# Loading the value weights as f32 on SyncE's queue and casting them on VectorE, in an eight-core attention and FFN block

## The chip, the cores and the metric

The kernel runs on all 8 cores of one Trainium2 chip. Each core handles one of 8 sequences with the same weights; no core talks to another. The metric is the device time in microseconds of the slowest core.

## What is computed

Cut to what matters, per sequence x of 2048 rows by 1024 columns:

```python
q = x @ w_q.T + b_q                 # 129 columns
k = x @ w_k.T + b_k                 # 129 columns
v = x @ w_v.T + b_v                 # 1024 columns
k_full, v_full = [k_0; k], [v_0; v] # one sink row in front
y = x + softmax(q @ k_full.T) @ v_full
x1 = layernorm(x + y)
W_eff = W + up_aux @ (lora_up @ (lora_down @ down_aux))
out = layernorm(x1 + x1 @ W_eff.T + b)
```

All inputs and the output are f32 in HBM. The kernel's matmuls on x, on the weights and on the probabilities take bf16.

## The kernel before, in words

Every engine has an instruction list written out by hand, and the engines meet at counting semaphores: `t` counts TensorE's stages, `v` VectorE's, `sc` ScalarE's, and each transfer adds 16 to a semaphore of its own. There is no planner; the order in each list is the order of the work.

The work has five stages on TensorE.

1. Projections of q and k. The transposed input xT (1024 x 2048) is loaded in 8 pieces of 128 rows (`XT`, bf16, 512 KB each as written), each with a small piece of wqkT in front of it. TensorE waits for piece c (`dgc[c]`), then runs four matmuls with it for q (L285). When all 8 pieces are in, it runs 32 matmuls for k (L294) and 32 more for the 129th column of both (L303).
2. Projection of v, 16 tiles of 128 rows, each 16 matmuls (L318). Before the first it waits for the value weights `wvb` (all 8 pieces, `dg3` at 128). VectorE adds the bias to each tile and writes `Vh` in bf16 (L524).
3. Row maxima of the scores, 16 tiles, TensorE against VectorE's reduce_max (L531, L534, L535).
4. Scores again, transposed, with exp on ScalarE into `PT`, and then probabilities times values, 16 tiles (L401 to L403), with the first layernorm on VectorE.
5. The effective weight, transposes of x1 (L442), and the FFN matmuls (L459) with the second layernorm.

Transfers. GpSimd's list issues the loads that change type on the way, f32 in HBM to bf16 in SBUF: 8 pairs of wqkT and xT (L221, L223), then the 8 pieces of wvT into `wvb` (L226), then k0m, k0e, v0r and a copy into `Ke2` (L228 to L232). They share one DMA queue (q0, software_dynamic). SyncE's list issues plain loads on another queue (q1, hardware_dynamic): the bias bvb (512 KB), bcols and idf (L243 to L245), and then it waits for VectorE's `V_PACKT` (L246), which comes in stage 4. `AR` is one SBUF area of 64 KB per partition that holds wqkb, wvb and XT in stages 1 and 2. `X1f` holds the biases in its first columns in those stages; its columns from 2048 on are first written in the layernorm of stage 4.

VectorE's list starts with memsets (L512 to L520), waits for the biases, and then for the first v tile.

Of the kernel before, what the change touches and what calls it, by code (L numbers as in the profile page):

```python
# [14 lines left out]
D = 1024  # L15
NT = 16
ND = 8
# [12 lines left out]
T_PACKT = 37  # L30
V_ONES = 1
V_VHONES = 2
V_VE0 = 2
V_SSINK = 19
V_M0 = 19
V_PACK = 36
V_PACKT = 37
SC_QM, SC_KM, SC_E2, SC_PSINK = 1, 2, 3, 4
T0B, SC0B = T_PACKT, SC_PSINK
TB = lambda tt: T0B + tt + 1  # L40
SCB = lambda tt: SC0B + tt + 1
T0C, V0C, SC0C = T0B + NT, V_PACKT, SC0B + NT
TC = lambda j: T0C + j + 1
# [72 lines left out]
def build_nc(debug=False):  # L116
    nc = bass.Bass("TRN2", target_bir_lowering=False)
# [5 lines left out]
    wvT_d = nc.dram_tensor("wvT", [D, D], F32, kind="ExternalInput")  # L123
# [19 lines left out]
    es = contextlib.ExitStack()  # L143
    sb = lambda name, shape, dt: es.enter_context(nc.sbuf_tensor(name, shape, dt))

    with es:
# [16 lines left out]
        X1f = sb("X1f", [128, NT * D], F32)  # L163
# [18 lines left out]
        v = es.enter_context(nc.semaphore("v"))  # L182
        sc = es.enter_context(nc.semaphore("sc"))
        gp = es.enter_context(nc.semaphore("gp"))
        dgc = [es.enter_context(nc.semaphore(f"dgc{i}")) for i in range(ND)]
        dg3 = es.enter_context(nc.semaphore("dg3"))
        dpk = es.enter_context(nc.semaphore("dpk"))
        dx = [es.enter_context(nc.semaphore(f"dx{i}")) for i in range(2)]
        dlp = es.enter_context(nc.semaphore("dlp"))

        AR = sb("AR", [128, 32768], BF16)
        wqkb = AR[:, 0:ND * 258]
        wvb = AR[:, 2064:2064 + ND * D]
# [23 lines left out]
        with nc.Block() as blk:  # L217
            @blk.gpsimd
            def _(g):
                for c in range(ND):  # L220
                    g.dma_start(wqkb[:, c * 258:(c + 1) * 258],  # L221
                                wqkT_d[c * 128:(c + 1) * 128, :]).then_inc(dgc[c], 16)
                    g.dma_start(XT[:, c * S:(c + 1) * S],  # L223
                                xT_d[c * 128:(c + 1) * 128, :]).then_inc(dgc[c], 16)
                for c in range(ND):
                    g.dma_start(wvb[:, c * D:(c + 1) * D],  # L226
                                wvT_d[c * 128:(c + 1) * 128, :]).then_inc(dg3, 16)
                g.dma_start(k0mb[:, :], k0m_d[:, :]).then_inc(dg, 16)  # L228
                g.dma_start(k0eb[:, :], k0e_d[:, :]).then_inc(dg, 16)
                g.wait_ge(v, V_ONES)  # L230
                g.dma_start(Vs[0:1, 0:D], v0r_d[:, :]).then_inc(dg, 16)
                g.dma_start(Ke2[1:2, :], PTsink[0:1, :]).then_inc(dg, 16)  # L232
                g.wait_ge(sc, SC_E2)
                g.dma_start(Ke2[0:1, :], Qe2[1:2, :]).then_inc(dg, 16)
                g.wait_ge(t, TB(NT - 1))
                g.dma_start(QmT[:, :], lpack_d[:, 0:2048]).then_inc(dlp, 16)
                g.dma_start(KmT[:, 0:64], lpack_d[:, 2048:2112]).then_inc(dlp, 16)
                g.dma_start(bbr, browp_d[:, :]).then_inc(dlp, 16)
                g.dma_start(onesS, onesp_d[:, :]).then_inc(dlp, 16)

            @blk.sync
            def _(sy):
                sy.dma_start(bvbs[:, :], bvb_d[:, :]).then_inc(dsy, 16)  # L243
                sy.dma_start(bcols[:, :], bcols_d[:, :]).then_inc(dsy, 16)
                sy.dma_start(idf[:, :], idf_d[:, :]).then_inc(dsy, 16)  # L245
                sy.wait_ge(v, V_PACKT)  # L246
                sy.dma_start(Qe2[1:2, :], packTf[0:16, :]).then_inc(dpk, 16)
                sy.dma_start(PTsink[0:1, :], packTf[16:32, :]).then_inc(dpk, 16)

                for j in range(NT):  # L250
                    if j >= 2:
                        sy.wait_ge(v, VC_Y(j - 2))
                    sy.dma_start(xs[j % 2][:, :],
                                 x_d[j * 128:(j + 1) * 128, :]).then_inc(dx[j % 2], 16)
                for c in range(ND):
                    if c == 0:
                        sy.wait_ge(v, VC_Y(NT - 2))
                    elif c == 1:
                        sy.wait_ge(v, VC_Y(NT - 1))
                    else:  # L260
                        sy.wait_ge(v, V_WEFF(c - 2))
                    sy.dma_start(WTs[c % 2][:, :],
                                 WT_d[c * 128:(c + 1) * 128, :]).then_inc(dx[c % 2], 16)
                for j in range(NT):
                    if j == NT - 1:
                        sy.wait_ge(sc, SCD_OUT(j))
                        sy.dma_start(out_d[j * 128:(j + 1) * 128, 0:512],
                                     o1s[j % 2][:, 0:512]).then_inc(dx[j % 2], 16)
                        sy.wait_ge(sc, SCD_OUT(j) + 1)
                        sy.dma_start(out_d[j * 128:(j + 1) * 128, 512:1024],  # L270
                                     o1s[j % 2][:, 512:1024]).then_inc(dx[j % 2], 16)
                    else:
                        sy.wait_ge(sc, SCD_OUT(j))
                        sy.dma_start(out_d[j * 128:(j + 1) * 128, :],
                                     o1s[j % 2][:, :]).then_inc(dx[j % 2], 16)
                sy.wait_ge(dx[0], DX_FINAL)
                sy.wait_ge(dx[1], DX_FINAL + 16)

            @blk.tensor
            def _(te):  # L280
# [27 lines left out]
                for tt in range(NT):  # L308
                    if tt < 2:
                        te.wait_ge(sc, SC_KM)  # L310
                    else:
                        te.wait_ge(v, V_VE0 + (tt - 2) + 1)
                    for n in range(2):
                        n0, n1 = n * 512, (n + 1) * 512
                        for c in range(ND):
                            if tt == 0 and n == 0 and c == 0:
                                te.wait_ge(dg3, 128)
                            ins = te.matmul(pv[tt % 2][:, n0:n1],  # L318
                                            XT[:, c * S + tt * 128: c * S + (tt + 1) * 128],
                                            wvb[:, c * D + n0: c * D + n1],  # L320
                                            start=(c == 0), stop=(c == ND - 1))
                    te.drain(fusable=True).then_inc(t, 1)  # L322
# [8 lines left out]
                for j in range(NT):  # L331
                    if j == 0:
                        te.wait_ge(v, V_SSINK)
                    elif j == 1:
                        te.wait_ge(v, V_VE0 + NT)
                    else:
                        te.wait_ge(v, V_M0 + (j - 2) + 1)
                    for n in range(NC4):
# [16 lines left out]
                def sb5(tt, n):  # L355
                    if tt % 2 == 0:
                        return pq[:, n * 512:(n + 1) * 512]
                    return (pv[n // 2])[:, (n % 2) * 512:(n % 2 + 1) * 512]
                te.wait_ge(v, V_M0 + 15)
                for n in range(NC4):  # L360
                    te.matmul(sb5(0, n), KmT[:, 0:128],
                              QmT[:, n * 512:(n + 1) * 512], start=True, stop=False)
                te.wait_ge(v, V_PACKT)
                for n in range(NC4):
# [17 lines left out]
                te.wait_ge(dpk, 32)  # L382
                te.wait_ge(v, V_PACKT)
                te.wait_ge(sc, SC0C)
# [126 lines left out]
            def _(ve):  # L511
# [6 lines left out]
                ve.memset(PTsink[0:1, :], 1.0)  # L518
                ve.memset(Vs[0:1, D:VW], 1.0).then_inc(v, 1)
                ve.memset(bass.AP(Vh, D, [[NT * VW, 128], [VW, NT]]), 1.0).then_inc(v, 1)  # L520
                ve.wait_ge(dsy, DSY_PRO)
                for tt in range(NT):
                    ve.wait_ge(t, T_VP0 + tt + 1)
# [72 lines left out]
            def _(s):  # L596
# [12 lines left out]
                             bias=bcols[0:2, 2:3], scale=1.0).then_inc(sc, 1)  # L609
                s.wait_ge(v, V_PACK)  # L610
                s.activation(packf[:, 16:32], psd[:, :], AF.Exp).then_inc(sc, 1)  # L611
# [123 lines left out]
```

## Time and profile before

| | us |
|---|---|
| median of the 2 timed runs (462.45 and 463.67) | 463.06 |
| the profiled execution, its own time | 463.37 |
| span of its slowest core, core 3 | 461.5 |
| spans of the 8 cores | 451.5 to 461.5 |
| TensorE busy on core 3, share of the span | 385.3, 83% |
| VectorE busy | 195.2, 42% |
| ScalarE busy | 103.1, 22% |

The span runs from a core's first to its last instruction. The profiled execution's own time is 1.9 us above it, for what lies around it. A busy TensorE is not TensorE at its peak: its matmuls are pipelined and their ends are modelled. All rows below are of core 3 unless they say otherwise. In the timeline rows the columns are start, duration, engine, line, operation, output and input tile, count, and in brackets the idle time before it with what ended it; "SPq" and "POOL" DMA rows are the issuing instructions, not the transfers. The GB/s of a DMA row count the bytes written, so a load that turns f32 into bf16 reads twice that.

### The profile page before, as it was taken

What the parts mean: (1) busy time and instruction counts of PE and PEld (TensorE: products, weight loads), DVE (VectorE), ACT (ScalarE), POOL (GpSimd) and SP (SyncE); (2) the same over time, 40 slices, a digit from 0 to 9 for tenths busy, and PEclk for the clock granted to TensorE, in tenths of its full rate; (3) what the DMA queues carried; (4) which work ended last, traced back from release to release, by engine and by line L of the source; (5) the groups of instructions that cost most, each with busy time, mean ns of one, the idle gap of its engine ahead of it and who ended that gap; (6) DMA issues with size and microseconds to landing.
All of it is one profiled execution on the core that took longest, in us unless ns stands there. A gap on an engine that the chain in (4) does not pass through costs nothing.

```text
span 461.5 us, 5161 instructions; the slowest of 8 cores (451.5 to 461.5 us)
## 1 busy us (share of the span) xinstructions
PE 385.3 (83%) x1893; PEld 167.2 (36%) x1893; DVE 195.2 (42%) x322; ACT 103.1 (22%) x120; POOL 17.7 (4%) x37
## 2 busy tenths in 40 slices
PE   0458999999988678879999999999967878999983
PEld 0112333333433223324444444444434454333331
DVE  7000033333299910002454454554553334676764
ACT  0002300000000038852211211112132342332333
POOL 8400000000000000010000000000000000000000
PEclk9999999999899979989999999999995579999997
DMA  7999100000000020042212112121121411223223
GB/s 127 163 163 171 21 0 1 0 0 0 1 1 1 0 92 0 1 65 58 85 47 90 48 50 88 47 84 54 47 91 52 163 60 45 92 92 138 114 114 138
DMA packets 10728, 30.06 MB, mean 65 GB/s; under 512 B 1744, under 2 KB 2896, under 8 KB 10704
## 3 DMA queue, kind: packets, MB, share of 16 engines
q1 hardware_dynamic: 6400, 21.57, 13.3%
q0 software_dynamic: 4304, 8.16, 11.3%
q8 instruction: 16, 0.26, 0.2%
q14 instruction: 8, 0.07, 0.1%
HBM read 28.95 MB, written 8.39 MB: 81 GB/s over the span
## 4 chain that ended last, share of the span: by engine, by line
issue 40%; PEld 29%; PEldq 10%; DVE 9%; DMA 6%; POOL 2%; DVEq 2%; ACT 1%; ACTq 0%; POOLq 0%
DMA AR<-xT 6%; PEld pv L401 6%; PEld pq L402 5%; PEld pv L318 5%; PEld pq L459 4%; DVE mcols L531 4%; PEld pv L442 3%; DVE modd L534 2%; PEldq L380 2%; PEldq L468 2%; PEldq L429 2%; PEld pq L403 1%; DVE modd L535 1%; PEldq L404 1%; POOL AR L221 1%
## 5 line engine op out<-in xcount | busy, mean ns | idle before, releaser
L403 PE MATMUL pq<-Vh,AR 128*128 128x512 bf16 x256 | 98.1, 383 | 0.0
L402 PE MATMUL pq<-Vh,AR 128*128 128x512 bf16 x256 | 97.3, 380 | 0.0
L459 PE MATMUL pq<-Vh,AR 128*128 128x512 bf16 x256 | 60.4, 379 | 6.3 <-issue 5.7
L318 PE MATMUL pv<-AR 128*128 128x512 bf16 x256 | 57.8, 379 | 3.8 <-issue 3.8
L524 DVE TENSOR_TENSOR Vh<-pv,X1f 128x1024 bf16<-128x1024 f32 x16 | 19.6, 1226 | 88.4 <-PEq L322 88.4
L401 PE MATMUL pv<-Vh,AR 128*128 128x1 bf16 x256 | 42.2, 165 | 7.1 <-DVEq L556 4.8
L401 PEld LDWEIGHTS pv<-Vh,AR 128*128 128x128 bf16 x256 | 25.2, 98 | 43.9 <-issue 15.6
L459 PEld LDWEIGHTS pq<-Vh,AR 128*128 128x128 bf16 x256 | 23.8, 97 | 39.7 <-issue 13.5
L318 PEld LDWEIGHTS pv<-AR 128*128 128x128 bf16 x256 | 23.9, 97 | 37.8 <-issue 11.3
L285 PE MATMUL pq<-AR 128*128 128x512 bf16 x32 | 14.9, 620 | 24.6 <-DMA AR<-xT 24.6
L402 PEld LDWEIGHTS pq<-Vh,AR 128*128 128x128 bf16 x256 | 24.7, 96 | 29.6 <-issue 1.1
L555 DVE RECIPROCAL smalls<-pv 128x1 f32<-128x1 f32 x16 | 2.7, 168 | 75.5 <-PEq L404 75.5
L626 ACT ACTIVATE o1s<-pq,smalls 128x1024 f32<-128x1024 f32 x16 | 17.8, 1115 | 63.0 <-DVEq L556 63.0
L442 PE MATMUL pv<-idf,X1f 128*128 128x128 f32 x128 | 24.5, 355 | 7.5 <-issue 3.3
L442 PEld LDWEIGHTS pv<-idf,X1f 128*128 128x128 f32 x128 | 19.7, 184 | 17.5 <-issue 17.5
L403 PEld LDWEIGHTS pq<-Vh,AR 128*128 128x128 bf16 x256 | 24.5, 96 | 0.0
L611 ACT ACTIVATE packf<-psd 128x16 f32<-128x16 f32 x1 | 0.2, 215 | 105.0 <-DVEq L548 105.0
L661 ACT ACTIVATE o1s<-xs,smalls 128x1024 f32<-128x1024 f32 x15 | 18.6, 1241 | 11.3 <-DVEq L508 11.3
L559 DVE SCALAR_TENSOR_TENSOR ys<-xs,o1s 128x512 f32<-128x512 f32 x16 | 11.1, 692 | 22.9 <-ACT o1s L626 22.9
L531 DVE TENSOR_REDUCE mcols<-pq 128x1 f32<-128x2048 f32 x8 | 18.2, 2281 | 3.5 <-PEq L348 3.5
L492 DVE TENSOR_TENSOR xs<-X1f,pq 128x512 f32<-128x512 f32 x15 | 10.3, 688 | 17.1 <-PEq L468 17.1
L589 DVE TENSOR_TENSOR Vh<-pq,xs 128x1024 bf16<-128x1024 f32 x8 | 9.8, 1224 | 18.2 <-PEq L429 18.2
(114 smaller groups left out, 424.5 us busy)
## 6 DMA issues: line engine op xcount, KB each, us to landing
xs<-x SPq DMA_DIRECT2D x16, 512.0 KB, 3.3
out<-o1s SPq DMA_DIRECT2D x15, 512.0 KB, 2.6
AR<-xT POOLq DMA_DIRECT2D x8, 512.0 KB, 18.8
xs<-WT SPq DMA_DIRECT2D x8, 512.0 KB, 3.4
AR<-wvT POOLq DMA_DIRECT2D x8, 256.0 KB, 31.4
AR<-wqkT POOLq DMA_DIRECT2D x8, 64.5 KB, 16.1
X1f<-bvb SPq DMA_DIRECT2D x1, 512.0 KB, 3.3
QmT<-lpack POOLq DMA_DIRECT2D x1, 512.0 KB, 5.0
```

What stands on the lines that cost most here:

```text
L285: te.matmul(pq[:, n0:n1], wqkb[:, c * 258: c * 258 + 128], XT[:, c * S + n0: c * S + n1], start=(c == 0), stop=(c == ND - 1))
L318: ins = te.matmul(pv[tt % 2][:, n0:n1], XT[:, c * S + tt * 128: c * S + (tt + 1) * 128], wvb[:, c * D + n0: c * D + n1], start=(c == 0), s ...
L401: te.matmul(PL[j % 2][:, 0:1], lhs, r3_, start=first, stop=last)
L402: te.matmul(PO[j % 2][:, 0:512], lhs, r1_, start=first, stop=last)
L403: te.matmul(PO[j % 2][:, 512:1024], lhs, r2_, start=first, stop=last)
L442: te.matmul(outp, X1f[:, j * D + b * 128: j * D + (b + 1) * 128], idf[:, :], is_transpose=True, start=(b % 4 == 0), stop=(b % 4 == 3))
L459: te.matmul(FO[j % 2][:, n0:n1], X1T[:, c * S + j * 128: c * S + (j + 1) * 128], WeffT[:, c * D + n0: c * D + n1], start=(c == 0), stop=False)
L524: ve.tensor_tensor(Vh[:, tt * VW: tt * VW + D], pv[tt % 2][:, :], bvbs[:, :], OP.add).then_inc(v, 1)
L531: ve.reduce_max(mcols[:, j:j + 1], pq[:, :], axis=AX).then_inc(v, 1)
L559: ve.scalar_tensor_tensor(ys[p][:, 0:512], xs[p][:, 0:512], 2.0, o1s[p][:, 0:512], OP.mult, OP.add)
L626: s.activation(o1s[p][:, :], PO[p][:, :], AF.Identity, scale=rls[p]).then_inc(sc, 1)
L661: s.activation(o1s[p][:, :], xs[p][:, :], AF.Identity, bias=nmrp[p], scale=r1p[p]).then_inc(sc, 1)
```

## The change

The eight wvT loads leave GpSimd's list. SyncE's list issues them instead, behind bvb, bcols and idf and ahead of its wait for `V_PACKT`, as plain f32 loads of 512 KB each into columns 8192 to 16383 of `X1f`, counted by a new semaphore `dwv`. VectorE, behind its memsets, waits for all eight and casts them with one tensor_copy into the same `wvb` in bf16. TensorE's wait ahead of the first v matmul is now for that copy (`V_WVCAST`) instead of for the loads. The later counts of `v` move up by one.

```diff
@@ constants
+V_WVCAST = 3
-V_VE0 = 2
+V_VE0 = 3
...
@@ GpSimd
-                for c in range(ND):
-                    g.dma_start(wvb[:, c * D:(c + 1) * D],
-                                wvT_d[c * 128:(c + 1) * 128, :]).then_inc(dg3, 16)
                 g.dma_start(k0mb[:, :], k0m_d[:, :]).then_inc(dg, 16)
@@ SyncE
                 sy.dma_start(idf[:, :], idf_d[:, :]).then_inc(dsy, 16)
+                for c in range(ND):
+                    sy.dma_start(X1f[:, 8192 + c * 1024: 8192 + (c + 1) * 1024],
+                                 wvT_d[c * 128:(c + 1) * 128, :]).then_inc(dwv, 16)
                 sy.wait_ge(v, V_PACKT)
@@ TensorE
                             if tt == 0 and n == 0 and c == 0:
-                                te.wait_ge(dg3, 128)
+                                te.wait_ge(v, V_WVCAST)
@@ VectorE
                 ve.memset(bass.AP(Vh, D, [[NT * VW, 128], [VW, NT]]), 1.0).then_inc(v, 1)
+                ve.wait_ge(dwv, 128)
+                ve.tensor_copy(wvb, X1f[:, 8192:16384]).then_inc(v, 1)
                 ve.wait_ge(dsy, DSY_PRO)
```

## Rows read from the trace of the kernel before

**Rows 1.** The page: the chain that ended last, by engine and line

```profile
issue 40%; PEld 29%; PEldq 10%; DVE 9%; DMA 6%; POOL 2%; DVEq 2%; ACT 1%; ACTq 0%; POOLq 0%
DMA AR<-xT 6%; PEld pv L401 6%; PEld pq L402 5%; PEld pv L318 5%; PEld pq L459 4%; DVE mcols L531 4%; PEld pv L442 3%; DVE modd L534 2%; PEldq L380 2%; PEldq L468 2%; PEldq L429 2%; PEld pq L403 1%; DVE modd L535 1%; PEldq L404 1%; POOL AR L221 1%
```

**Rows 2.** The timeline, 0 to 75 us: issues, and TensorE's first three stages

```profile
1.08 0.38 SPq L243 DMA_DIRECT2D X1f<-bvb  x1
...
1.98 0.43 SPq L245 DMA_DIRECT2D idf<-idf_in  x1
2.22 0.56 POOL L223 DMA_DIRECT2D AR<-xT  x1
...
9.48 0.67 POOL L223 DMA_DIRECT2D AR<-xT  x1
10.00 4.37 POOL L226 DMA_DIRECT2D AR<-wvT  x8
...
11.12 1.86 PE L285 MATMUL pq<-AR 128*128 128x512 bf16 x4 [11.12 <-DMA AR<-xT]
...
37.70 1.86 PE L285 MATMUL pq<-AR 128*128 128x512 bf16 x4 [1.66 <-DMA AR<-xT]
...
39.64 9.14 PE L294 MATMUL pv<-AR 128*128 128x512 bf16 x32
...
49.02 7.07 PE L303 MATMUL pq<-AR 128*2 128x512 bf16 x32 [0.24 <-issue]
...
56.43 3.61 PE L318 MATMUL pv<-AR 128*128 128x512 bf16 x16 [0.34 <-issue]
...
60.17 1.23 DVE L524 TENSOR_TENSOR Vh<-pv,X1f 128x1024 bf16<-128x1024 f32 x1 [49.06 <-PEq L322]
```

**Rows 3.** Windows: length, busy PE, PEld, DVE, ACT, POOL; clock, DMA share, GB/s

```profile
4.00:8.00 4.00, 0.00 (x0) 0.00 (x0) 3.46 (x3) 0.00 (x0) 4.00 (x9) 1.00 0.91 103
8.00:37.00 29.00, 13.05 (x28) 3.04 (x28) 2.58 (x4) 0.00 (x0) 8.39 (x17) 1.00 1.05 162
37.00:48.00 11.00, 10.22 (x34) 3.83 (x35) 0.00 (x0) 3.25 (x2) 0.00 (x0) 1.00 1.01 160
48.00:52.00 4.00, 3.76 (x18) 1.37 (x17) 0.00 (x0) 2.12 (x2) 0.00 (x0) 1.00 0.09 14
```

**Rows 4.** The source view of L226: the landing of the eight wvT loads

```profile
DMA to landing us min/median/max: 28.0/31.4/35.9
```

**Rows 5.** DMA queues over the span: packets, MB, share of 16 engines

```profile
q1 hardware_dynamic: 6400, 21.57, 13.3%
q0 software_dynamic: 4304, 8.16, 11.3%
```

**Rows 6.** DMA queues, 4 to 8 us and 8 to 37.7 us

```profile
q0 software_dynamic: 210, 0.34, 82.9%
q1 hardware_dynamic: 237, 0.07, 7.7%
```

```profile
q0 software_dynamic: 2316, 4.81, 105.2%
```

**Rows 7.** DMA, 0 to 8 us in 40 slices: GB/s written

```profile
GB/s 0 0 0 0 0 0 0 0 0 0 184 205 102 82 389 369 389 389 370 110 51 105 181 172 146 128 120 41 82 0 41 164 61 123 82 41 143 123 102 146
```

**Rows 8.** VectorE's groups by form: busy and mean ns, idle before

```profile
L524 DVE TENSOR_TENSOR Vh<-pv,X1f 128x1024 bf16<-128x1024 f32 x16 | 19.6, 1226 | 88.4 <-PEq L322 88.4
...
L575 DVE TENSOR_SCALAR X1f<-ys,smalls 128x1024 f32<-128x1024 f32 x16 | 13.0, 813 | 1.3
...
L527 DVE COPY ssink<-pq 128x16 f32<-128x16 f32 x1 | 0.2, 174 | 2.6 <-PEq L330 2.6
```

**Rows 9.** The cores' spans and granted clocks

```profile
core 3: 461.5 us, clock 0.947
...
core 5: 451.5 us, clock 0.969
```

**Rows 10.** The window 335 to 372 us, core 3 and core 5, columns as before

```profile
335.00:372.00 37.00, 28.08 (x115) 16.15 (x113) 15.50 (x19) 11.25 (x17) 0.00 (x0) 0.62 0.32 103
```

```profile
335.00:372.00 37.00, 26.43 (x145) 16.26 (x144) 17.14 (x20) 15.95 (x23) 0.00 (x0) 0.86 0.30 101
```

More of the change, by code:

```diff
@@ L32 @@
 V_VHONES = 2
-V_VE0 = 2
[L34 to L37, printed above, removed]
+V_WVCAST = 3
+V_VE0 = 3
+V_SSINK = 20
+V_M0 = 20
+V_PACK = 37
+V_PACKT = 38
 SC_QM, SC_KM, SC_E2, SC_PSINK = 1, 2, 3, 4
@@ L185, in build_nc @@
         dgc = [es.enter_context(nc.semaphore(f"dgc{i}")) for i in range(ND)]
-        dg3 = es.enter_context(nc.semaphore("dg3"))
         dpk = es.enter_context(nc.semaphore("dpk"))
@@ L189, in build_nc @@
         dlp = es.enter_context(nc.semaphore("dlp"))
+        dwv = es.enter_context(nc.semaphore("dwv"))
         AR = sb("AR", [128, 32768], BF16)
```

## The prediction, made before the changed kernel ran

> **What bounds the kernel now.** I read the chain of waits on the page first [rows 1]. Most of it is TensorE's own work ("issue" and weight loads), and one item stands apart: 6% of the span, 28 us, is the transfer of xT. So I went to the timeline of the first 75 us [rows 2]. TensorE's first matmul starts at 11.12 us, when piece 1 of xT lands, and the last group of four at 37.70, when piece 8 lands. Each group takes 1.86 us, and every one of the 8 is released by the transfer of xT. From 37.70 on TensorE has no gap that matters: k from 39.64, the 129th columns from 49.02, the first v tile from 56.43. So the start of the kernel is bound by the DMA until 37.7 us, and by TensorE from there.
>
> The windows then say how full the DMA is [rows 3]. From 8 to 37 us its busy share is 1.05 (packets overlap a little) with 162 GB/s written, which is 324 GB/s read, as q0's loads turn f32 into bf16. From 37 to 48 us it is still 1.01, and from 48 us it falls to 0.09. What fills it from 37 to 48 us is wvT: issued from 10.00 to 14.4 us [rows 2], landed 28.0 to 35.9 us after issue [rows 4]. The last issue is at about 13.6 us (one eighth of 4.37 us before the end of the group), so the last piece is in by about 13.6 + 35 = 49 us. The first v matmul starts at 56.43 us. The value weights are early by 7 us, and they hide wholly behind the 17 us of matmuls that follow the last xT piece. That is because they queue behind xT: first in, first out, the critical transfer went first.
>
> **The change, part by part.**
>
> *The loads leave q0.* GpSimd's list gets shorter by 4.37 us of issuing, from 10.00 to 14.4 us. Behind it stand k0m, k0e, v0r and the copy into Ke2, whose results are wanted in stage 3, far behind: worth nothing. The xT issues stand ahead of wvT and are over at 10.15 us; they don't move. TensorE doesn't wait for wvT now, so removing it from q0 gains 0 on the path.
>
> *The loads come onto q1.* SyncE issues idf at 1.98 us, 0.43 us per issue, so the eight follow from 2.4 to about 5.9 us [rows 2]. That is long before the xT pieces have been moved, so for the first time q1 and q0 have much to move at once, on the same 16 engines. What SyncE does next is a wait for V_PACKT, which comes in stage 4; issuing eight more costs it nothing.
>
> How long does the DMA need for them? The bytes are 1024 x 1024 x 4 = 4.19 MB. Over the whole span q1 moved 21.57 MB in 13.3% of 461.5 us = 61.4 us of all 16 engines [rows 5]: 351 GB/s, or 11.9 us for 4.19 MB. At its best, the bvb load alone, q1 writes 389 GB/s [rows 7]: 10.8 us. On q0 the same weights took about the same: 4.19 MB read at 324 GB/s is 12.9 us. The work is thus neither created nor removed, it is moved from behind xT to beside it.
>
> How the engines share is the question. If each serves the two queues by turns, wvT (a third of the bytes read, smaller packets) is through before xT is, whatever the exact split, and the last xT piece is late by all of wvT's engine time. A gain stands against it: from 4 to 8 us the two queues together fill 82.9 + 7.7 = 90.6% [rows 6], so 0.4 us of idle engine is there to be used. The engines are uneven too: by 37.7 us q0 had written 0.34 + 4.81 = 5.15 MB [rows 6], while all of xT and wqkT is 4.72 MB. Some engines were already 0.43 MB into wvT when the slowest ended xT, 9% ahead on the average; a queue shared otherwise might give the slowest engine up to that back (2.7 us at 162 GB/s), or nothing.
>
> The sum on the path: 10.8 to 11.9 us, of which I take the middle, 11.3 us (all of it on the path, since share 1.05 shows no free engine after 8 us), less 0.4 us: **+10.9 us** on the last xT piece. All stages behind it shift as a block.
>
> The Trainium skill bears on the sharing. "DMA: Bandwidth & Descriptors", section "Queues, rings and completion order", says that each engine goes round robin between the queue rows that have work, packet by packet. By that rule wvT is not held behind xT, and the sum stands. No stretch of this trace has both queues loaded for long, so no row shows it yet.
>
> *The cast.* One tensor_copy of 128 x 8192, f32 to bf16, from SBUF. No such row exists. From below: the SBUF f32 TENSOR_SCALAR of 1024 takes 813 ns, a tiny COPY 174 ns [rows 8], so 0.64 us per 1024 and 8 x 0.64 + 0.17 = 5.3 us; from above: the PSUM TENSOR_TENSOR of 1024 takes 1226 ns, x 8 = 9.8 us. I take 5.3, since the SBUF row is the nearest. VectorE has nothing to do from 11 to 60 us (49.06 us idle ahead of its first L524) [rows 2]. When does wvT land? Not before 5.9 + 2 us, and with q1 getting a third of the engines or more, by 3.9 + 3 x 11.9 = 40 us. The cast then ends by 40 + 9.8 = 50 us at the latest, and TensorE wants it at 56.43 + 10.9 = 67.3 us. Cover of 17 us: it costs nothing. If wvT had to go wholly behind xT, the cover would be gone: see rival 2.
>
> *The wait on VectorE.* Behind `dwv` stand the bias wait and the first v add, wanted at 60 + 11 us. Nobody waits for VectorE before; ScalarE's early waits are for V_ONES, signalled ahead. Cost 0. The new count on TensorE takes the place of a wait: 0.
>
> *Against the measured time.* The profiled execution took 463.4 us, 0.3 above the median of 463.06. 463.4 + 10.9 = **474.3 us**.
>
> **The rivals.**
>
> *1. The two queues overlap, and the DMA as a whole becomes faster (not slower).* Place: 4 to 40 us. q0 reads 324 GB/s, while q1 has been seen at 389 [rows 7]. If 324 is q0's own limit and not the engines', the second queue fills what q0 leaves. Up to the last xT piece 8.39 + 1.06 + 4.19 = 13.64 MB must be read, from about 3.9 us when bvb is in. At 389 GB/s that is 35.1 us, the last piece is ready at 39.0 instead of 37.7: +1.3 us, 464.7 us. At q1's mean of 351 it is 38.9 us, ready at 42.8: +5.1 us, 468.5 us. It decides at a common rate above about 315 GB/s plus what the threshold asks: under +9.3 us needs 13.64 MB in 43.1 us, 316 GB/s. Against it: a share of 1.05 says that each engine has a packet in work all the time under q0 alone, and q0 spends 11.3% of 461.5 us = 52.1 us on 8.16 MB written, about 16 read [rows 5], 310 GB/s: the cost per byte read is close to q1's. For it: 324 against 351 and 389. Serial service gives a common rate of 13.64 / (33.8 + 10.9) = 305, so the gap between forecast and rival is not wide.
>
> The Trainium skill, "HBM Reference", section "Specifications (TRN2)", gives each core of a busy pair about 358 GB/s. By that figure alone 13.64 MB take 38.1 us, which would give an estimate of +4.3 us, inside this rival; no row shows a limit of that kind.
>
> *2. wvT lands last (no change).* If q1 gets so little beside q0 that xT keeps its times, wvT is in at about 49 us as now, and the cast follows at 49 + 5.3 to 9.8 = 54.3 to 58.8 us. Against 56.43 that is 0 to +2.4 us: 463.4 to 465.8 us. For it speaks that q0's packets are larger; against it that bvb got nearly all of the engines while q0's first loads were already issued [rows 2, 7].
>
> *3. The clock grows kinder (not slower, or faster).* The slowest core is slow for another reason: from 335 to 372 us core 3 was granted 0.62 of the clock, core 5 0.86 [rows 10], that is more time at 1.2 GHz of TensorE's two levels, after the busy stretch before it ends; their spans are 10.0 us apart [rows 9]. If the shift of everything by 11 us moved all cores to the short kind, 463.4 + 10.9 - 10.0 = 464.3 us; with rival 1 on top, down to 454.7 us, which is faster. Against it: both runs before gave 462 to 464, so among eight cores one is regularly of the long kind, and a shift of all work together leaves its pattern as it is.
>
> *4. The queues hurt each other.* If mixed traffic is less efficient, wvT may cost more than the 12.9 us that it cost on q0: 463.4 + 12.9 = 476.3 us and slightly above.
>
> **How the numbers follow.** The forecast, serial sharing (+8.5 to +12 us, 472 to 475.5 us), gets 0.60; rival 1 0.22; rival 2 0.05; rival 3 0.05, of which 0.02 faster than before by over 2%; rival 4 0.08. The predicted time is 474.3 us. About 2% (9.3 us) is what a measurement of this kernel can tell from no change. The forecast lies only 1.6 us above that line, so some 0.06 of its own chance falls inside it: slower 0.62, same 0.36, faster 0.02. The range goes from 466 (the middle of rival 1) to 477 us.
>
> **What would show it.** Right: the groups of L285 come at wider intervals from the start, the last at about 48.6 us (37.7 + 10.9) instead of 37.70; the DMA share stays near 1.0 or above to about 48 us and then falls, with q1's 4.19 MB inside the first 40 us; L294, L303 and the first L318 start at about 50.5, 60 and 67.3 us; the copy is over before 50 us and TensorE's wait for V_WVCAST shows no idle time. From there on the stages have their old lengths. Wrong: the last L285 before about 43 us would be rival 1; at 37.7, with VectorE's copy in TensorE's waits, rival 2; a shifted start with an unshifted end, rival 3.

## The result, and the profile after

The changed kernel takes 473.52 us (median of 12 runs) against 462.01 us (10 runs). It takes 1.0239 times the time before, 95% interval 1.0209 to 1.027, or +11.0 us. Forecast: 474.3 us, +10.9. All ratios here are of the fast runs alone, as in some runs the cores of one die are granted a lower clock and take longer, so a ratio is not quite the quotient of the medians.

The profiled execution was the quickest of them, 470.03 us. Its chain of waits has xT at 9% where [rows 1] has 6%. First the timeline of its slowest core, core 6 (columns as in [rows 2]):

```profile
2.44 5.94 SPq L245 DMA_DIRECT2D X1f<-wvT  x8
...
12.64 1.86 PE L286 MATMUL pq<-AR 128*128 128x512 bf16 x4 [12.64 <-DMA AR<-xT]
19.79 1.86 PE L286 MATMUL pq<-AR 128*128 128x512 bf16 x4 [5.28 <-DMA AR<-xT]
...
37.34 4.43 DVE L523 CAST AR<-X1f 128x8192 bf16<-128x8192 f32 x1 [26.24 <-DMA X1f<-wvT]
...
50.54 1.87 PE L286 MATMUL pq<-AR 128*128 128x512 bf16 x4 [0.94 <-DMA AR<-xT]
52.49 8.88 PE L295 MATMUL pv<-AR 128*128 128x512 bf16 x31
...
69.01 3.61 PE L319 MATMUL pv<-AR 128*128 128x512 bf16 x15 [0.34 <-issue]
```

Against [rows 2]: the second group starts 7.2 us after the first, where it took 4.2 before, and the last at 50.54 instead of 37.70. Behind it every stage has its old length: k 8.9 us against 9.1, the first v tile 3.61 us in both. The cast is over at 41.8 us, 27 us before TensorE wants it. Cores differ by a microsecond or two here, and these two rows are of different cores, so I compare the mean over the 8 cores of the start of the last q matmul: 39.2 us before, 51.0 after, +11.8. It is the second of the two starts in the source view of the line, here for core 3 before and core 6 after:

```profile
L285 PE MATMUL pq<-AR x32: 582/631/634, 11.1 to 38.9; 128*128 128x512 bf16 x32
```

```profile
L286 PE MATMUL pq<-AR x32: 582/631/634, 12.6 to 51.8; 128*128 128x512 bf16 x32
```

The windows (columns as in [rows 3]), and the DMA queues from 24 to 32 us (packets, MB, share of 16 engines):

```profile
12.00:16.00 4.00, 1.86 (x4) 0.43 (x4) 0.00 (x0) 0.00 (x0) 0.56 (x2) 1.00 1.07 258
28.00:32.00 4.00, 0.56 (x2) 0.00 (x0) 0.00 (x0) 0.00 (x0) 0.00 (x0) 1.00 1.03 244
44.00:48.00 4.00, 1.77 (x5) 0.44 (x4) 0.00 (x0) 0.00 (x0) 0.00 (x0) 1.00 0.95 162
48.00:52.00 4.00, 3.06 (x8) 0.73 (x6) 0.00 (x0) 0.00 (x0) 0.00 (x0) 1.00 0.14 20
```

```profile
q0 software_dynamic: 337, 0.68, 51.6%
q1 hardware_dynamic: 345, 1.25, 50.1%
```

From 12 to 44 us the share is 1.00 to 1.09 in every window of 4 us, as with q0 alone in [rows 3]; the GB/s are higher because wvT is now written as f32. What is read is the same: with q0's bytes counted twice, 324, 320 and 331 GB/s from 12 to 20, 20 to 28 and 28 to 36 us (means over the 8 cores), against 325 and 330 before (16 to 24 and 24 to 32 us). The engines give the two queues nearly equal numbers of packets, 337 to 345, and about half of their time each. So q0 gets half of what it had: 0.68 MB in 8 us, where it wrote 1.97 MB in the 12 us from 24 to 36 us before. The share falls at 48 us, as before; only the order of the transfers is another. By the round-robin rule of the Trainium skill ("DMA: Bandwidth & Descriptors", "Queues, rings and completion order") the counts would be equal, and the trace agrees.

One thing in this profile misleads: the slowest core's span grew by only 7.0 us (461.5 to 468.5). The window of stage 5, 346 to 383 us on core 6, against 0.62 on core 3 in [rows 10]:

```profile
346.00:383.00 37.00, 27.25 (x135) 16.17 (x134) 16.90 (x24) 12.51 (x19) 0.00 (x0) 0.77 0.32 102
```

Cores 2, 3 and 6 had 0.60 to 0.62 there before; no core has under 0.77 in this execution after. That is a draw of the clock in one execution; the ratio of all gives the +11.0.

### The profile page after: what moved, and what is told of

It reads as the page before. It is cut to its first block, busy times and chain, and to the rows that moved or that the text cites. A ratio compares the mean times of both kernels' runs of the same rounds, so it can differ in the third digit from the quotient of the medians.

```text
span 468.5 us, 5127 instructions; the slowest of 8 cores (461.4 to 468.5 us)
## 1 busy us (share of the span) xinstructions
PE 377.1 (80%) x1857; PEld 164.7 (35%) x1893; DVE 199.6 (43%) x323; ACT 103.1 (22%) x120; POOL 13.5 (3%) x29
## 4 chain that ended last, share of the span: by engine, by line
issue 39%; PEld 28%; PEldq 10%; DVE 9%; DMA 9%; POOL 2%; DVEq 2%; ACT 1%; ACTq 0%; POOLq 0%
DMA AR<-xT 9%; PEld pv L402 5%; PEld pq L403 5%; PEld pv L319 5%; PEld pq L460 4%; DVE mcols L534 4%; PEld pv L443 3%; DVE modd L537 2%; PEldq L405 2%; PEldq L381 2%; DVE modd L538 1%; PEldq L469 1%; PEld pq L404 1%; PEldq L430 1%; POOL AR L222 1%
## 5 line engine op out<-in xcount | busy, mean ns | idle before, releaser
L404 PE MATMUL pq<-Vh,AR 128*128 128x512 bf16 x255 | 97.5, 382 | 1.2
L403 PE MATMUL pq<-Vh,AR 128*128 128x512 bf16 x241 | 91.6, 380 | 0.0
L460 PE MATMUL pq<-Vh,AR 128*128 128x512 bf16 x251 | 60.0, 379 | 5.9 <-issue 5.2
L319 PEld LDWEIGHTS pv<-AR 128*128 128x128 bf16 x256 | 23.9, 97 | 37.8 <-issue 11.3
L443 PE MATMUL pv<-idf,X1f 128*128 128x128 f32 x128 | 21.4, 322 | 7.6 <-ACT AR L637 3.5
L443 PEld LDWEIGHTS pv<-idf,X1f 128*128 128x128 f32 x128 | 17.2, 166 | 15.8 <-issue 15.8
L664 ACT ACTIVATE o1s<-xs,smalls 128x1024 f32<-128x1024 f32 x15 | 18.6, 1240 | 10.9 <-DVEq L509 10.9
L286 PEld LDWEIGHTS pq<-AR 128*128 128x128 bf16 x32 | 3.5, 127 | 48.0 <-issue 48.0
```

The costliest lines, as they stand in the source:

```text
L286: te.matmul(pq[:, n0:n1], wqkb[:, c * 258: c * 258 + 128], XT[:, c * S + n0: c * S + n1], start=(c == 0), stop=(c == ND - 1))
L319: ins = te.matmul(pv[tt % 2][:, n0:n1], XT[:, c * S + tt * 128: c * S + (tt + 1) * 128], wvb[:, c * D + n0: c * D + n1], start=(c == 0), s ...
L403: te.matmul(PO[j % 2][:, 0:512], lhs, r1_, start=first, stop=last)
L404: te.matmul(PO[j % 2][:, 512:1024], lhs, r2_, start=first, stop=last)
L443: te.matmul(outp, X1f[:, j * D + b * 128: j * D + (b + 1) * 128], idf[:, :], is_transpose=True, start=(b % 4 == 0), stop=(b % 4 == 3))
L460: te.matmul(FO[j % 2][:, n0:n1], X1T[:, c * S + j * 128: c * S + (j + 1) * 128], WeffT[:, c * D + n0: c * D + n1], start=(c == 0), stop=False)
```

## The experiments

"Last xT" is the mean start of the last q matmul over the 8 cores of the profiled execution, times are medians, and the change is worked out from the ratio. The kernel before was timed again beside the experiments (medians of 462.4 to 462.7 us), and each ratio is against that.

| run | last xT | time | ratio (95%) | change |
|---|---|---|---|---|
| before | 39.2 | 462.0 | 1 | 0 |
| changed | 51.0 | 473.5 | 1.0239 (1.0209 to 1.027) | +11.0 |
| wvT behind xT (e1) | 38.4 | 468.2 | 1.0134 (1.01 to 1.0168) | +6.2 |
| wvT behind 6 pieces (e2) | 40.3 | 461.7 | 1.0 (0.9974 to 1.0026) | 0 |
| wvT first on q0 (e3) | 50.7 | 473.3 | 1.0247 (1.0204 to 1.0289) | +11.4 |
| cast four times (e4) | 51.0 | 472.3 | 1.0204 (1.015 to 1.0258) | +9.4 |
| all on q1 (e5) | 38.3 | 459.8 | 0.9958 (0.9937 to 0.9979) | -1.9 |
| bias behind xT (e6) | 37.4 | 460.5 | 0.9944 (0.9916 to 0.9972) | -2.6 |
| half of wvT early (e7) | 46.7 | 468.8 | 1.0127 (1.0071 to 1.0182) | +5.9 |
| wvT behind 3 pieces (e8) | 49.8 | 471.7 | 1.0196 (1.016 to 1.0231) | +9.1 |
| k beside q (e9) | 36.6 | 455.6 | 0.9856 (0.9825 to 0.9887) | -6.7 |
| k beside q, all on q1 (e10) | 37.6 | 458.8 | 0.9906 (0.9876 to 0.9935) | -4.3 |

**e1. The loads issued behind the last xT piece.** All else as in the changed kernel.

```diff
+                sy.wait_ge(dgc[7], 32)
                 for c in range(ND):
                     sy.dma_start(X1f[:, 8192 + c * 1024: ...
```

> Sharing theory (the loads cost only because they run beside xT): with SyncE waiting for the last xT piece before it issues wvT, the last group on xT starts at 37.7 us as in the kernel before. wvT needs 10.8 to 11.9 us plus some 2 us from issue, so it lands at about 50 to 52 us, the cast of 4.4 us ends at 55 to 56, and TensorE wants it at 56.4: 462 to 463 us, no change against before. Rival (the new queue, the f32 form, the cast or the new wait on VectorE carries the cost itself): 470 us or more.

xT kept its times, as the theory says, but the kernel was 6.2 us slower: the cover was gone. Timeline, then q1 from 38 to 60 us, both of core 7:

```profile
37.58 5.53 SPq L246 DMA_DIRECT2D X1f<-wvT  x8
...
54.84 4.43 DVE L524 CAST AR<-X1f 128x8192 bf16<-128x8192 f32 x1 [43.73 <-DMA X1f<-wvT]
...
59.41 5.30 PE L320 MATMUL pv<-AR 128*128 128x512 bf16 x16 [3.53 <-DVE AR L524]
...
64.94 3.61 PE L320 MATMUL pv<-AR 128*128 128x512 bf16 x16 [0.23 <-issue]
```

```profile
q1 hardware_dynamic: 1152, 4.19, 61.3%
```

My landing time was wrong. 4.19 MB took 61.3% of 22 us = 13.5 us of the engines, 311 GB/s, not 351 to 389. About 2 us passed before the first packets, as expected, and in the rest of the 17.3 us from issue to landing not all engines were busy (share 0.46 from 52 to 55 us). The weights came at 54.8 us (51.6 to 55.1 on the eight cores), the cast ended at 59.3, and TensorE waited 3.53 us for it. After that idle stretch the first v tile took 5.30 us instead of 3.61, with this window over it (columns as in [rows 3]):

```profile
61.00:65.00 4.00, 3.77 (x12) 1.25 (x10) 0.16 (x1) 0.00 (x0) 0.00 (x0) 0.63 0.00 0
```

The granted clock was 0.63, so part of the tile ran at 1.2 GHz, the lower of TensorE's two levels. That makes 4.7 us by the second tile (64.94 against 60.27 us before). The other 1.5 us fit the lower clock over the whole span (0.943 to 0.959 on the eight cores, 0.947 to 0.969 before), but no run isolates them.

**e2. The loads issued when six pieces are in.** As e1, with `dgc[5]`.

> wvT is issued when six of the eight xT pieces are in (30.0 us). Theory, the two queues are served by turns with about equal shares of the engines' time: the 7.7 us of xT that are left take 7.7 / 0.52 = 14.8 us, last group on xT at about 44.8 us, +7.1 us, 469 us. Rival, q1 goes ahead of q0: all of wvT in front, +11 to +12 us, 473 to 474 us. Rival, q0 goes ahead: 0, 462 us.

The change costs nothing here: the cost is in the moment, not in the queue, the form or the cast. My +7.1 was wrong for a reason that the queues show (core 4, 32 to 34 and 34 to 36 us):

```profile
q0 software_dynamic: 184, 0.28, 98.6%
q1 hardware_dynamic: 13, 0.05, 6.8%
```

```profile
q1 hardware_dynamic: 89, 0.35, 50.6%
q0 software_dynamic: 71, 0.10, 32.4%
```

Issued at 29.98 us, q1 hardly moves before 34: 13 packets against 184. In e8 it is the same, with one packet on q1 by 23 us for an issue at 19.30. Why the first packets take some 4 us beside a busy q0, no run shows. By 34 us q0 has written 4.58 of its 4.73 MB, and what it still writes in the next 2 us, 0.10 MB, takes 32.4% of the engines' time: most have no xT left that wvT could delay. The last xT moves by 1.1 us. wvT was in at 50.6 us and cast at 55.0, and v began at 56.03, so the cover was 1 us.

**e3. All the weights on one queue.** The kernel before, with the `wvT` loop of GpSimd's list moved in front of the loop over wqkT and xT.

> No second queue and no cast on VectorE: the eight wvT loads with their change of type stand first in GpSimd's list, ahead of wqkT and xT. Theory, the cost is the engines' time for wvT in front of the last xT piece, whatever queue it is on: 4.19 MB read at 324 GB/s is 12.9 us, last group on xT at about 50.6 us, 474 to 475 us. Rival, the mixing of two queues makes the loss (or a part of it): well under 473 us.

The last xT comes at 50.7, like the changed kernel's 51.0, with one queue for all the weights, the cast in the transfer and no new wait (core 6):

```profile
49.49 1.87 PE L285 MATMUL pq<-AR 128*128 128x512 bf16 x4 [1.18 <-DMA AR<-xT]
```

Bytes in front of the last xT piece make the loss; the second queue is only how they got there. The 50.6 that I expected was reckoned from core 3's 37.70, though. In means over the cores the shift is +11.5 us, 1.4 us less than the 12.9 of engine time, and why is open.

**e4. The cast four times over.**

```diff
+                ve.tensor_copy(wvb, X1f[:, 8192:16384])   # this line and the next stand three times
+                ve.drain()
                 ve.tensor_copy(wvb, X1f[:, 8192:16384]).then_inc(v, 1)
```

> The changed kernel with the cast made four times (17.7 us instead of 4.4). Theory, the cast is hidden with over 25 us to spare: it ends at about 55 us, TensorE wants it at 69 us, the time is that of the changed kernel, 473.5 us. Rival, the cast stands on the path: +13 us, 486 us.

Three more casts cost nothing that these runs can tell (ratio 1.015 to 1.0258 against the changed kernel's 1.0209 to 1.027): the last one (core 1) ends at 55.8 us, and the first v matmul starts behind its own stage.

```profile
51.38 4.43 DVE L529 CAST AR<-X1f 128x8192 bf16<-128x8192 f32 x1
...
68.35 3.61 PE L319 MATMUL pv<-AR 128*128 128x512 bf16 x16 [0.34 <-issue]
```

**e7 and e8. How much, and when.** e7: four loads at once, four behind `dgc[5]`. e8: all behind `dgc[2]`.

> The changed kernel with four of the wvT loads issued at once and four when six xT pieces are in. Theory, the cost is proportional to the bytes that run beside xT: half of the changed kernel's 11.7 us on the last xT piece, 5.9, plus the 1.1 us that the late issue cost with all eight: last group on xT at about 44.5 us, 468 to 469 us. Rival, having two queues busy costs a fixed amount: 472 us or more.

> The changed kernel with all eight wvT loads issued when three xT pieces are in (about 19 us). Theory, turns: both queues then have about half of the engines, wvT needs some 24 us for that and is still through before xT, so all of it is paid: last group on xT at 48 to 50 us, 472 to 474 us, as if issued at once. Rival, the later it is issued the smaller the cost, in proportion to the time left of xT (18 of 35 us): +6 us, 468 us.

e7: last xT +7.4 (7.0 expected), time +5.9 us: half the bytes early cost about half, with the late half's 1.1 us on top. e8: last xT +10.6, time +9.1 us, not +6: issued 17 us later it costs nearly as much, since by turns most of wvT still runs beside xT. It was not through before xT, as I had expected, but a microsecond behind it (core 0):

```profile
48.82 1.86 PE L287 MATMUL pq<-AR 128*128 128x512 bf16 x4 [3.58 <-DMA AR<-xT]
49.89 4.43 DVE L524 CAST AR<-X1f 128x8192 bf16<-128x8192 f32 x1 [38.79 <-DMA X1f<-wvT]
```

Of the issues tried here, only the one near xT's end (e2) was free.

**e6. The other bytes in front of xT.** The kernel before, with bvb and idf behind the last xT piece; bcols gets a semaphore of its own for ScalarE's wait.

```diff
+                sy.dma_start(bcols[:, :], bcols_d[:, :]).then_inc(dbc, 16)
+                sy.wait_ge(dgc[7], 32)
                 sy.dma_start(bvbs[:, :], bvb_d[:, :]).then_inc(dsy, 16)
```

> The kernel before with bvb and idf (0.59 MB) issued behind the last xT piece, only the small bcols stays in front. Theory, every byte in front of the last xT piece is paid in engine time, on either queue: 0.59 MB at 351 to 389 GB/s, 1.5 to 1.7 us earlier, last group on xT at about 36.1 us, 460.5 us. Rival, the 16 engines have slack at the start (q0's first packets come late anyway): no change, last group at 37.5 us or later, 462 us.

The same law with the other sign: 0.59 MB out of the way, last xT 1.8 us earlier (1.6 expected), the kernel 2.6 us faster (1.3 to 3.9).

**e5. xT plain on q1 too.** xT goes as f32 into X1f and is cast by VectorE in 8 pieces; wvT, bvb and idf follow on q1, wvT into columns whose pieces are cast already.

> A version that might beat both kernels: xT is loaded plainly as f32 on SyncE's queue (q1) into X1f, ahead of bvb and idf, and cast by VectorE piece by piece (about 1.2 us each); wvT follows on the same queue, so it stays behind xT. Only wqkT (1.06 MB) stays on q0. If q1 keeps 351 GB/s (its mean over the kernel before): 9.45 MB are read in 26.9 us, last group on xT at about 31 us instead of 37.7, 455 to 457 us. At the 300 GB/s that the eight wvT loads had alone in the run with wvT behind xT: last group at about 35 us, 459 to 460 us. Rival, q1 is no faster than q0 with casts, and the cast of the last piece comes on top: 462 us or more.

The time is the 459 to 460 us of the slower forecast, but the last xT moved by 0.9 us (39.2 to 38.3), where that forecast had 2.7 (37.7 to 35). Windows of core 3, and its queues from 24 to 32 us:

```profile
8.00:16.00 8.00, 1.86 (x4) 0.43 (x4) 4.87 (x6) 0.00 (x0) 1.19 (x2) 1.00 1.03 293
16.00:24.00 8.00, 3.60 (x8) 0.86 (x8) 2.45 (x2) 0.00 (x0) 0.00 (x0) 1.00 1.02 299
24.00:32.00 8.00, 3.86 (x9) 0.87 (x8) 2.45 (x2) 0.00 (x0) 0.00 (x0) 1.00 1.02 318
```

```profile
q1 hardware_dynamic: 339, 2.38, 84.8%
q0 software_dynamic: 339, 0.16, 17.2%
```

The GB/s are of both queues and count q0's wqkT as written. With q0's bytes counted twice, 317 GB/s are read from 8 to 32 us (mean over the 8 cores), where q0 alone read 320 in the kernel before: for the same bytes the plain queue is no faster. The turns are equal again, 339 packets each, though q1's hold 7 KB and q0's 0.5 KB. So the small wqkT packets cost 17% of the engines' time, q1 moves its 2.38 MB in 85% (351 GB/s of its own time), and wqkT comes last. The groups of q wait for it and not for the cast of xT, which for this one was over at 29.8 us:

```profile
32.55 1.87 PE L292 MATMUL pq<-AR 128*128 128x512 bf16 x4 [1.59 <-DMA AR<-wqkT]
```

A version with wqkT ahead of xT was not run, so what all of xT on q1 can give is open. The 1.9 us are no more than what e6 has by moving the bias alone.

**e9 and e10. Versions that use the wait.** TensorE is idle most of the time while xT comes in, and PSUM has room for q and k together. e9 is e6 with the k matmuls of each piece behind its q matmuls; e10 the same on e5.

```diff
                 for c in range(ND):
                     ... four q matmuls on piece c
+                    ... four k matmuls on piece c, into pv
```

> A version that might beat both: the kernel before with bvb and idf behind xT, and TensorE's 32 matmuls for k done piece by piece beside those for q while it waits for xT, instead of behind the last piece. The k block of 9.1 us goes from behind the last piece; the last group grows by 1.7 us, and the evacuation of q with its table load (3.3 us), hidden by the k block so far, is exposed in front of the 129th columns. So -9.1 + 1.7 + 3.3 = -4.1 us on top of the 1.4 us of the run with bvb behind xT; v would start at about 51 us, and wvT is in at about 48 to 50 us: 456 to 457 us. Rival, wvT or the bias becomes late and takes the gain back: v starts at 55 us, 460 to 461 us.

> The same regrouping of k beside q on the version with xT and wvT both plain on q1 and cast by VectorE. There the value weights were cast from 49.0 to 53.4 us and v began at 54.6 us, so there is only 1.2 us of cover. Theory, the cast of wvT becomes the bound: v starts at 53.4 us, 458 to 459 us, behind the run with k beside q on q0. Rival, the engines' time is what counts and wvT moves with it: 456 us.

e9 is the best version, 455.6 us. Timeline of core 0:

```profile
35.70 1.02 PE L287 MATMUL pq<-AR 128*128 128x512 bf16 x4 [1.33 <-DMA AR<-xT]
36.55 1.03 PE L294 MATMUL pv<-AR 128*128 128x512 bf16 x4
...
41.20 8.75 PE L305 MATMUL pq<-AR 128*2 128x512 bf16 x32 [3.62 <-ACT QmT L602]
...
50.33 3.61 PE L320 MATMUL pv<-AR 128*128 128x512 bf16 x16 [0.37 <-DMA AR<-wvT]
```

The last group now takes 1.02 us, not 1.86. The granted clock reads 1.00 over both, but matmuls of 512 columns follow each other every 0.21 us here and every 0.43 us before (four in 36.55 less 35.70 us here; weight loads at 11.50 and 11.93 us there), the ratio of TensorE's two levels: with twice the work per piece it ran at 2.4 GHz. The evacuation of q is exposed as expected (3.62 us), and the 129th columns run longer behind it (8.75 against 7.07). So the last group did not grow by the 1.7 us that I had expected, and the 129th columns grew by 1.7 us that I had not: the sum of -4.1 us came true by that luck (18.7 us from the start of the last q group to v before, 14.6 now). v starts 5.2 us earlier than before (50.85 against 56.01, mean over the cores), and wvT has just landed. In e10 v starts at 53.3 us (53.4 expected), and it stays behind e9.

## Why the prediction was right

*The loads leave q0:* 0 on the path. Right: nothing but xT releases the eight groups, before and after.

*The loads on q1, +10.9 us on the last xT piece:* right in mechanism, the size a little low, +11.8 measured. e3 shows that the engines' time is the cause, e7 that half the bytes cost about half, e2 that nothing else in the change costs. That the number came so close is partly luck: inside the term two sizes were off and nearly cancelled. q1's rate of 351 to 389 GB/s came from a mean over the span and from one lone load. For wvT it was 311 in e1 and 312 in the changed kernel (1.25 MB in 50.1% of 8 us), so wvT needs 13.5 us of engine time, not 11.3 (13.4 in the changed kernel itself: q1's share from 0 to 56 us is 27.4%, 3.4% before, mean over the cores). Against it stands something that gives back 1.3 us: 13.5 less the 0.4 of idle engine less 11.8. I had named the uneven engines of two queues that share, 0 to 2.7 us, and taken nothing. But e3 has nearly the same gap, 1.4 us, with all the weights on one queue, so the sharing alone does not explain it, and the cause stays open.

*By turns:* right (337 and 345 packets). wvT landed at 37.3 us, inside the bound of 40.

*The cast:* bounds 5.3 to 9.8 us, measured 4.43, below both: scaling the 813 ns row up gave 0.64 us per 1024 elements, and the cast took 0.54. It didn't matter in the changed kernel, as e4 shows.

*The shift as a block:* right for stages 1 and 2 (v starts +11.6 us). The sum for the whole kernel is +11.0; the later clock adds or takes a few us in single executions.

*The rivals.* Overlap (1) fell: both queues together read 13.64 MB at 293 GB/s (50.5 less 3.9 us), below the 316 that it needed, and beside each other they read no more per microsecond than q0 alone (320 to 331 against 325 and 330 GB/s). By the Trainium skill, "HBM Reference", "Specifications (TRN2)", a core of a busy pair gets about 358 GB/s. Single cores reached it here over 8 us (core 0 of e2, 36 to 44 us: 359, plain loads almost alone), but the mean over the 8 cores stayed at 303 to 341 where the share was about 1. wvT last (2) did not happen by itself, but e1 built it, and it cost 6.2 us, more than the 0 to 2.4 I gave it, as the landing was later than 49 us and TensorE's pause cost clock. The kinder clock (3) is visible in the profiled execution (0.77 against 0.62) and not in the median. Mutual harm (4) fell: e3, with the weights on one queue, is as slow.

## What to carry to other kernels

Where the DMA engines are full, a transfer's place in time is its price: moving one that was early but not urgent onto another queue beside the critical one cost the critical one nearly its whole engine time (11.8 of 13.4 us), however well it was itself hidden. Ask of every byte ahead of the transfer that the compute waits for whether it must be there; 0.59 MB of biases cost 1.8 us on the last xT here (e6), and the kernel 1.3 to 3.9. A compute engine that waits for a load piece by piece can take later work on the same pieces into the gaps, and that won more than any order of queues tried here (e9). And where two queues take turns by packets, the one with small packets moves few bytes per turn: beside xT in 7 KB packets, wqkT in 0.5 KB ones came last (e5).

## What I had not expected

A plain f32 queue kept busy on all eight cores was no faster than a queue that casts: 317 GB/s read in e5 against 320, though a single plain load had shown 389. And an idle TensorE can cost twice: in e1 a pause of 3.5 us on core 7 made the next 16 matmuls 1.7 us longer, while in e9 four matmuls of stage 1, with more work per piece, took 1.02 us instead of 1.86.
